# Where six pieces of the slot ring are loaded: during the sharing chunks, or behind x at the start of summing

## What was changed

Before, all six parts of the ring (12 pieces) were loaded one piece ahead of each of the last 12 pairs of sharing chunks. Now parts 0 to 2 (6 pieces) are loaded ahead of the last 6 pairs, and parts 3 to 5 (6 pieces) are issued right after the two loads of `x`, ahead of the first summing chunk's step. The data that is loaded, its sizes and the buffers are the same.

```diff
+AHEAD_PARTS = 3
...
             def first_pieces(i):
 
-                ahead = -(-PART_FROM[RING] // (2 * MINIS))
-                assert ahead <= SHARE_PAIRS - RING * PIECES
+                ahead = -(-PART_FROM[AHEAD_PARTS] // (2 * MINIS))
+                assert ahead <= SHARE_PAIRS - AHEAD_PARTS * PIECES
                 if i == 0:
                     for b in range(2):
                         e.wait_ge(s_slot_out[b], 16 * len(STORES) * (ahead + 1))
-                p, z = divmod(i, PIECES)
+                load_piece(*divmod(i, PIECES))
+
+            def load_piece(p, n):
+
                 lo, hi = PART_FROM[p:p + 2]
-                a, z = (lo + (hi - lo) * (z + y) // PIECES for y in range(2))
+                a, z = (lo + (hi - lo) * (n + y) // PIECES for y in range(2))
                 load_tiles(0, p, a, z)
 
-            sharing_loop(e, step, apart=RING * PIECES, between=first_pieces)
+            sharing_loop(e, step, apart=AHEAD_PARTS * PIECES, between=first_pieces)
             for b in range(2):
                 e.wait_ge(s_slot_out[b], 16 * len(STORES) * (SHARE_PAIRS + 1))
             e.wait_ge(s_xz, 1)
             e.dma_start(xs[:, 0:NT, :].rearrange("p (g t) d -> p g (t d)", t=GT),
                         x[0:NT * P, :].rearrange("(g p t) d -> p g (t d)", p=P, t=GT)).then_inc(s_x, 16)
             e.dma_start(xs[0:REST, NT, :], x[NT * P:, :]).then_inc(s_x, 16)
+            for p in range(AHEAD_PARTS, RING):
+                for n in range(PIECES):
+                    load_piece(p, n)
             jump = summing_loop(e, step)
```

## The computation

```python
def ref(node_feat, edge_feat, senders, receivers, W1, b1, W2, b2):   # 6250 nodes x 64, 200000 edges x 64
    in_agg = segment_sum(edge_feat, receivers, num_segments=6250)    # receivers are sorted
    out_agg = segment_sum(edge_feat, senders, num_segments=6250)     # senders are not
    h = relu(concatenate([in_agg, out_agg, node_feat], axis=1) @ W1 + b1)
    return h @ W2 + b2
out = layernorm(x + ref(x, edge_attr_64, src, dst, W1, b1, W2, b2))
```

## Baseline

| what | before |
|---|---|
| time, median of 3 runs | 1351.47 us (1349.61 to 1359.76) |
| the profiled execution: time | 1349.3 us |
| its span | 1347.5 us |
| PE busy | 1130.7 us (84%) |
| DVE busy | 1155.0 us (86%) |
| ACT busy | 1043.6 us (77%) |
| POOL busy | 1038.8 us (77%) |
| summing matmuls L1741 | 349.1 us busy, x9600 |
| sharing matmuls L1717 | 474.4 us busy, x4640 |
| DMA queue of SyncE (q1) | 220.14 MB, 57.5% of 16 engines' span |
| mean DMA rate | 186 GB/s |

### Profiler output for the unedited kernel

One profiled execution on the slowest core, in us unless ns is written; L12 is line 12 of the kernel. 1 busy time (PEld: TensorE's weight loads), 2 busy tenths in 40 slices (PEclk: granted clock), 3 DMA queues, 4 the chain that ended last, 5 costly groups with the idle time before them and its releaser, 6 DMA issues.

```text
span 1347.5 us, 61434 instructions
## 1 busy us (share of the span) xinstructions
PE 1130.7 (84%) x22113; PEld 940.0 (70%) x22113; DVE 1155.0 (86%) x3420; ACT 1043.6 (77%) x2337; POOL 1038.8 (77%) x639
## 2 busy tenths in 40 slices
PE   2768478888888889888888897999899989989996
PEld 2547477777777778777777786777777777777742
DVE  6687589889999889898889897988899989988786
ACT  6543378888888778887788787899998989888742
POOL 3888888888888887788787787888887777777333
PEclk9977699999999999999999998999999999999998
DMA  9442499999999999999999999988889888887541
GB/s 301 52 45 17 78 194 197 196 197 205 207 207 201 194 204 197 202 212 192 223 210 230 223 226 211 217 213 203 217 214 219 209 202 215 210 193 185 146 134 44
DMA packets 254738, 250.74 MB, mean 186 GB/s; under 512 B 103635, under 2 KB 214068, under 8 KB 254390
## 3 DMA queue, kind: packets, MB, share of 16 engines
q1 hardware_dynamic: 165512, 220.14, 57.5%
q0 software_dynamic: 88928, 27.99, 26.7%
q10 hardware_dynamic: 144, 0.48, 0.1%
HBM read 141.10 MB, written 107.41 MB: 184 GB/s over the span
## 4 chain that ended last, share of the span: by engine, by line
PE 31%; DMA 25%; issue 18%; POOL 16%; ACT 6%; DVE 2%; POOLq 1%; SPq 0%; ACTq 0%; DVEq 0%
DMA out_tables<-payload,target 23%; PE psum L1741 21%; POOL out_tables L784 16%; PE psum L1928 2%; PE psum L1717 2%; ACT apart L948 1%; PE psum L1693 1%; ACT to_node L956 1%; PE psum L1883 1%; DMA feat<-in_edge_attr 1%; PE psum L1940 1%; PE psum L1700 1%; PE psum L1763 1%; ACT parts L868 1%; DMA rows_i<-in_dst 1%
## 5 line engine op out<-in xcount | busy, mean ns | idle before, releaser
L784 POOL DMA_INDIRECT out_tables<-payload,target x604 | 1005.4, 1665 | 236.8 <-issue 161.6
L1717 PE MATMUL psum<-parts,to_slot 128*128 128x194 bf16 x4640 | 474.4, 252 | 109.8 <-ACT slots_out L879 100.6
L1717 PEld LDWEIGHTS psum<-parts,to_slot 128*128 128x128 bf16 x4640 | 391.5, 99 | 158.7 <-ACT slots_out L879 118.3
L879 ACT ACTIVATE slots_out<-psum 128x388 bf16<-128x388 f32 x800 | 351.1, 500 | 78.2 <-PE psum L1717 65.2
L1741 PE MATMUL psum<-to_node,slots_in 64*64 64x313 bf16 x9600 | 349.1, 295 | 28.5 <-issue 25.3
L1741 PEld LDWEIGHTS psum<-to_node,slots_in 64*64 64x64 bf16 x9600 | 287.8, 106 | 77.7 <-issue 41.3
L1324 DVE TENSOR_SCALAR to_slot<-iota_h,slot 128x480 bf16<-128x480 f16 (+1 forms) x960 | 302.2, 370 | 39.0 <-PE psum L1717 37.7
L1363 DVE TENSOR_SCALAR to_node<-iota_h,slot_rel 128x318 bf16<-128x318 f16 x800 | 238.4, 323 | 15.0 <-PE psum L1741 12.9
L948 ACT ACTIVATE apart<-iota_h,slot_rel 128x318 bf16<-128x318 f16 x400 | 202.9, 552 | 0.1
L956 ACT ACTIVATE to_node<-apart 128x318 bf16<-128x318 bf16 x400 | 167.5, 460 | 6.8 <-PE psum L1741 4.6
L1363 DVE TENSOR_SCALAR to_node<-iota_rows,slot_rel 128x318 bf16<-128x318 f16 x400 | 141.5, 354 | 0.1
(11 more groups left out here) (138 smaller groups left out, 886.7 us busy)
## 6 DMA issues: line engine op xcount, KB each, us to landing
slots_in<-slot_tiles SPq DMA_DIRECT2D x376, 194.0 KB
slot_tiles<-slots_out SPq DMA_DIRECT2D x160, 388.0 KB
feat<-in_edge_attr SPq DMA_DIRECT2D x195, 256.0 KB
slot_tiles<-slots_out SPq DMA_DIRECT2D x80, 194.0 KB
out_tables<-payload,target POOLq DMA_INDIRECT x604
out_tables<-zeros POOLq DMA_DIRECT2D x4, 1600.0 KB
feat<-out_tables SPq DMA_DIRECT2D x48, 128.0 KB, 2.3
slots_in<-slot_tiles SPq DMA_DIRECT2D x48, 97.0 KB
```

What stands on the lines that cost most here:

```text
L784: e.indirect_dma_start(out_tab, at, payload[b][:, t, :], None, element_offset=k * TABLE_ROWS * D, compute_op=ALU.add).then_inc(s_tab[k], 16)
L879: e.activation(slots_out[b][:, g:g + n, m, :], round_bank(b, r)[:, 0:n * SLOT_W].rearrange("p (g w) -> p g w", w=SLOT_W), ACT.Copy).then_i ...
L1717: last = e.matmul(round_bank(b, r)[:, o:o + SLOT_W], to_slot[m][:, COLUMN_FROM[k] + t * P:COLUMN_FROM[k] + (t + 1) * P], parts[b][:, SHARE ...
```

## On the chip

Run time went up by 1.1%.

The changed kernel takes 1368.48 us (median of 14 runs, 1363.8 to 1375.37), against 1353.8 us for the kernel before in the same comparisons (median of 14 runs, 1346.01 to 1368.31). The ratio is 1.0107, with a 95% interval of 1.0080 to 1.0134: slower by 14.5 us (1353.8 x 0.0107), between 10.8 and 18.1 us. The prediction had the direction and its reason; its time, 1357 us, and its range to 1364 us were too low. The kernel before took 2.3 us more here than the 1351.5 us that the forecast started from, so of the 11.5 us between 1357.0 and 1368.5 us, 2.3 come from the start and 9.2 from a loss larger than forecast.

A forecast was written before the change was run, and what follows sets the result against it. It took sharing as bound by a chain of waits through scatter DMAs, GpSimd issues and late matmuls, and summing by TensorE. 1351.5 - 2.4 relief + 7.9 TensorE loss = 1357.0 us, range 1347 to 1364.

The forecast's parts named there:

- the queue, and that the loss stays: SyncE queue into summing: pieces delay the edge load from 823.8 to near 839; TensorE sets the pace afterwards, keeping its loss.
- the hold of "about 10 us": Second summing chunk: edges land near 843 instead of being taken at 832.69, holding ScalarE about 10 us.
- the six pieces at 15 us: Issuing queue between x and the edge load: one piece takes 2.08 + 0.59 us to issue, six about 15 us.
- the lead of 2.6 us: TensorE in summing: 12 one-hot tiles ahead, worth 2.6 us, absorb part of the wait for ScalarE's quarter of the tiles.
- 2.4 us of relief in the sharing chunks: Last sharing chunks: six pieces fewer save 0.4 us each, 2.4 us in all, with bounds 0 to 6.
- 7.9 us of loss on TensorE: Summing chunks: TensorE loses 7.5 to 8 us after its tile lead is used; the sum takes 7.9.
- The path to the other side: Queue and sharing chunks: edge load in time or delay made up, plus about 6 us of relief, giving 1346 us.

## Looking back

### Why the prediction was right in its direction and wrong in its size

**The cause.** The change is slower because the 24 DMAs of the six late pieces stand ahead of the next edge load in the SyncE queue, which issues in program order. The load went out 20.3 us after x instead of 1.2 us, ScalarE waited 14.9 us for it, and TensorE stood idle for 13.9 us. With the edge load put ahead of the pieces and nothing else changed, the loss fell from 14.5 us (10.8 to 18.1) to 5.1 us (0.9 to 9.2); with 24 tiny DMAs there, and all pieces left in the sharing chunks, it was 15.8 us (10.0 to 21.4). The first shows that the order does it, the second that the queue's issue time alone suffices.

**Right: the queue, and that the loss stays.** The prediction said that the edge load would be held back by the issuing of the pieces, that ScalarE would wait for it, and that TensorE would not make up what it lost. The traces bear this out. These are the last edge loads of the summing chunks, before and after (SPq is the SyncE queue; the lines of the changed kernel are numbered higher by 1 to 7):

```profile
1167.63 1.00 SPq L623 DMA_DIRECT2D feat<-in_edge_attr  x2
```

```profile
1186.00 1.00 SPq L624 DMA_DIRECT2D feat<-in_edge_attr  x2
```

Counted from the issue of x (822.57 before, 826.06 after), they come after 345.1 and 359.9 us. The changed kernel was 14.9 us later there, as long as the wait: over the 300 us of summing between, hardly anything was made up.

**Wrong: the hold of "about 10 us".** Counted from x, ScalarE took the edges 14.8 us later than before (its wait was 14.9 us), against 10.3 us forecast. This is the term of the sum that was mis-sized most. The prediction priced the six pieces at 15 us. The figures that it gave for one piece, 2.08 + 0.59 us and a small gap, make 16.3 us for six, so a part is a slip in its own arithmetic. They took 19.1 us (827.20 to 846.31). At the usual 0.59 us and a gap of 0.04 us, 24 DMAs are 15.2 us; the rest is three long ones, the first with 2.45 us and two more with 1.60 and 1.47 us. The first DMA behind x was a long one with 24 tiny DMAs too (2.28 us), and in the kernel before the two DMAs of the edge load behind x took 2.57 us, where those of the edge loads in the sharing chunks took about 1.0 us. So the row of that load had the warning in it. The edge load went out 3.8 us later behind x than the forecast had it, and its landing took 4.7 us and not 4.

**Wrong: the lead of 2.6 us.** The prediction let TensorE wait for ScalarE's quarter of the one-hot tiles and subtracted the 12 tiles that TensorE has ready ahead of its sums. TensorE did use up all the tiles that were built, but the wait that ended last was another: ScalarE splits the edges, VectorE subtracts with the result, VectorE in its order then compares for the scatter path, and TensorE's next transposing matmul needs that comparison. From ScalarE's start to that matmul it took 3.67 us in the kernel before (832.69 to 836.36), with no wait of TensorE there. It took 3.05 us in the changed kernel (850.97 to 854.02), 3.06 us with whole parts in that place (824.25 to 827.31), and 3.05 us with 24 tiny DMAs there (832.87 to 835.92). So TensorE had 0.6 us to spare, and that is all that it was spared: counted from x, its matmul was 14.2 us late where ScalarE was 14.8 us late. Before, then after:

```profile
832.69 1.05 ACT L858 ACTIVATE parts<-feat 128x1024 bf16<-128x1024 f32 x1
...
834.98 0.69 DVE L1390 TENSOR_TENSOR same<-psum,cols_code 128x512 bf16<-128x512 f32 x1
...
836.36 0.39 PE L1700 MATMUL psum<-rows_code,ident_bf 98*128 98x512 bf16 x1
```

```profile
850.97 1.07 ACT L865 ACTIVATE parts<-feat 128x1024 bf16<-128x1024 f32 x1 [14.88 <-DMA feat<-in_edge_attr]
...
853.28 0.69 DVE L1397 TENSOR_TENSOR same<-psum,cols_code 128x512 bf16<-128x512 f32 x1
...
854.02 0.61 PE L1707 MATMUL psum<-rows_code,ident_bf 98*128 98x512 bf16 x1 [13.94 <-DVE same L1397]
```

**Left out: the slow restart.** The prediction didn't name a cost that then took more than this back: after the pause TensorE ran slow. Two lines of its timeline in the changed kernel show the first tiles behind the wait and the same kind of tiles some us later:

```profile
855.35 1.78 PE L1748 MATMUL psum<-to_node,slots_in 64*64 64x313 bf16 x24
...
860.79 2.60 PE L1748 MATMUL psum<-to_node,slots_in 64*64 64x313 bf16 x72
```

That is 74 ns a matmul right after the pause and 36 ns later. The same run of work, from this transposing matmul to the next one, took 6.06 us here (854.02 to 860.08) and 4.50 us before (836.36 to 840.86): 1.6 us more. Counted from the issue of x, TensorE was 14.2 us late ahead of that work and 15.7 us late behind it.

**Not borne out: 2.4 us of relief in the sharing chunks.** Twelve pieces added to other sharing pairs cost 6.3 us (2.4 to 10.2), so as a price of adding, 0.4 us a piece is fair. But with six pieces fewer in the last pairs, the late parts loaded whole behind the edge load, and no wait for edges or slots left, the kernel took 1.0019 times the time before (0.9993 to 1.0044). So at most 1 us of relief is compatible with that interval unless another cost, which no wait shows, hides in that kernel. Why adding costs more than removing gives back stays open.

**The sum again.** Forecast: 7.9 us of loss on TensorE (a hold of about 10 less the lead) and 2.4 us of relief, 5.5 us in all. Measured: 14.8 us of hold, 0.6 less on the way to TensorE, 1.6 more by the slow restart, and little or nothing of relief: 15.7 us in the trace, from unrounded times, against 14.5 us (10.8 to 18.1) from the runs.

**The path to the other side** was an edge load in time, or a delay made up, and 6 us of relief. None of it came.

### What to carry to other kernels

A queue that issues in program order has a capacity in DMAs as well as in bytes. Before a burst is moved to a new place in it, count the DMAs of the burst times their issue time at that place, and look at the first load behind it: how long after its issue does its reader want it? Here the reader had 4 us of slack and the burst took 19 us. And a reader that starts a chain through three engines, each in order, hands the delay on nearly in full: of 14.8 us the last engine was spared 0.6, and the slow matmuls after the pause took more than that back. The tiles in hand didn't help: TensorE works them off ahead of the same matmul in both kernels, and it was this matmul that waited. So look for the first thing that the last engine needs from the chain, and not only for the one with the largest buffer.

The piece size that suits a spread-out load (one piece, 24 DMAs over six pairs) takes more of the queue in a burst than it has to: whole parts at the same place needed 9.0 us of it and not 19.1, and ScalarE waited 9.8 us and not 14.9. With the edges first, 24 DMAs left 5.1 us of waits for slot parts, and whole parts in 12 DMAs left none. The runs of these two, at 1.0038 and 1.0019 times the time before, don't tell them apart.

### What the runs showed of the hardware

The time that SyncE spends on a DMA hardly depended on its size. A DMA of 4 KB, 97 KB or 194 KB mostly took 0.59 to 0.60 us, with 0.04 us to the next. So in the changed kernel one of 97 KB (32 rows of 3104 B, 99,328 B) started every 0.63 us (one at 844.94 us, the next at 845.57). From that, an estimate: at this pace the queue can feed 99,328 B / 0.63 us = 158 GB/s with DMAs of this size, below the 280 GB/s at which the DMA engines ran in all with DMAs of 194 KB. The Trainium skill, DMA: Bandwidth & Descriptors, section on issuing engines that are not separate DMA queues, calls the sequencer's time to initiate a DMA "usually small relative to the DMA itself". For a single DMA the trace agrees: the first one of the edge load took 0.48 us of the queue, and the edges landed 4.1 us after the issue of the second. In a burst the issue times add up all the same: 24 of them held the queue for 19.1 us. The Trainium skill, Perfetto Trace Analysis, section on what "DMA-bound" means, lists a solid issuing track as one of the ways to be DMA-bound; the changed kernel is such a case from 826.06 to 846.31, and the one with whole parts at the same place is the other, with the DMA share at 1.05.

A pause of 13.9 us on TensorE ended with a granted clock of 0.54 in 850 to 860 us, close to its 1.2 GHz level, and 1.00, its 2.4 GHz level, in 860 to 880 us. Before, the clock was 1.00 from 840 us on. The price was 1.6 us here, about a tenth of the pause.
